# New orders of the same instructions on ScalarE, VectorE, POOL and SyncE in a graph-attention layer with layernorm

**Profile.** How to read it: one execution, slowest core, us unless ns; L and a number is a source line. 1 busy time by engine, 2 the same in 40 slices (tenths; PEclk the granted TensorE clock), 3 DMA queues, 4 the chain that set the end, 5 groups by cost and what they waited for, 6 DMA issues and landing times.

```text
span 119.2 us, 3410 instructions; the slowest of 8 cores (116.8 to 119.2 us)
## 1 busy us (share of the span) xinstructions
PE 110.1 (92%) x1458; PEld 87.1 (73%) x1458; DVE 76.8 (64%) x113; ACT 64.8 (54%) x107; POOL 49.8 (42%) x59
## 2 busy tenths in 40 slices
PE   7996999999999999999899999999999999797920
PEld 5753588888887888888587788878888787675920
DVE  0322849293938979529558998899967594705461
ACT  4205234828720076007859089825675879946961
POOL 1000000000000680399999969448946955030340
PEclk9999999999999999999999999999999999999998
DMA  2899998991000057971103013200115005350125
GB/s 75 176 215 298 294 279 293 271 247 61 0 0 5 5 93 138 371 276 50 47 19 74 0 30 92 67 0 5 47 46 160 19 5 154 91 203 13 75 88 176
DMA packets 9183, 13.60 MB, mean 114 GB/s; under 512 B 1360, under 2 KB 3920, under 8 KB 9168
## 3 DMA queue, kind: packets, MB, share of 16 engines
q1 hardware_dynamic: 8736, 12.99, 38.8%
q10 hardware_dynamic: 432, 0.39, 1.0%
HBM read 9.18 MB, written 2.10 MB: 95 GB/s over the span
## 4 chain that ended last, share of the span: by engine, by line
PE 58%; DMA 13%; POOL 11%; ACT 6%; issue 4%; DVE 3%; SPq 2%; POOLq 0%; DVEq 0%; ACTq 0%
PE ps_r L798 8%; PE ps_r L799 7%; PE ps_r L800 7%; DMA x_raw<-in_xT 7%; DMA resid<-in_x 6%; PE ps_s L880 5%; PE ps_r L920 5%; POOL x_raw L349 5%; PE ps_r L916 4%; PE ps_r L917 4%; PE ps_r L899 4%; PE ps_s L814 3%; PE ps_s L819 2%; PE ps_s L824 2%; ACT w_stage L464 2%
## 5 line engine op out<-in xcount | busy, mean ns | idle before, releaser
L342 POOL TENSOR_TENSOR x_raw<-x_raw,row_max 128x1024 f32<-128x1024 f32 x8 | 15.9, 1998 | 40.1 <-DVE row_max L639 40.1
L464 ACT COPY w_stage<-w_stage 32x512 f32<-32x512 f32 x32 | 19.7, 616 | 12.9 <-DVE w_stage L655 9.0
L349 POOL TENSOR_TENSOR x_raw<-x_raw,row_inv 128x1024 f32<-128x1024 f32 x8 | 15.2, 1904 | 0.0
L655 DVE STREAM_TRANSPOSE w_stage<-x_raw 128x1024 f32<-128x1024 f32 x8 | 9.8, 1228 | 8.0 <-POOL x_raw L349 8.0
L916 PE MATMUL ps_r<-wo_hi,oT_hi 128*128 128x512 f32 (+1 forms) x36 | 13.1, 371 | 0.8 <-ACT oT_hi L471 0.8
L454 ACT ACTIVATE x_raw<-x_raw 128x1024 f32<-128x1024 f32 x8 | 8.4, 1057 | 9.0 <-POOL x_raw L342 8.9
L917 PE MATMUL ps_r<-wo_lo,oT_hi 128*128 128x512 f32 (+1 forms) x36 | 12.9, 366 | 0.0
L798 PE MATMUL ps_r<-wv_hi,x_hi 128*128 128x512 f32 x32 | 12.9, 404 | 0.0
L799 PE MATMUL ps_r<-wv_lo,x_hi 128*128 128x512 f32 x32 | 12.5, 390 | 0.0
L800 PE MATMUL ps_r<-wv_hi,x_lo 128*128 128x512 f32 x32 | 12.5, 390 | 0.0
L358 POOL TENSOR_TENSOR resid<-resid,bo_rows 128x512 f32<-128x512 f32 x8 | 10.2, 1286 | 5.4 <-DMA resid<-in_x 5.4
(11 more groups left out here) (86 smaller groups left out, 225.5 us busy)
## 6 DMA issues: line engine op xcount, KB each, us to landing
resid<-in_x SPq DMA_DIRECT2D x4, 512.0 KB, 9.0
w_stage<-w_stage SPq DMA_DIRECT2D x32, 64.0 KB, 2.0
x_raw<-in_xT SPq DMA_DIRECT2D x7, 256.0 KB, 8.5
out<-resid SPq DMA_DIRECT2D x7, 256.0 KB, 2.0
w_stage<-in_Wk SPq DMA_DIRECT2D x4, 256.0 KB, 8.5
w_stage<-in_Wv SPq DMA_DIRECT2D x4, 256.0 KB, 6.9
x_raw<-in_Wo SPq DMA_DIRECT2D x4, 256.0 KB, 5.6
w_stage<-in_Wq SPq DMA_DIRECT2D x3, 256.0 KB, 8.8
```

Source lines behind the costliest of these rows:

```text
L342: nc.gpsimd.tensor_tensor(scores[p % SB], scores[p % SB], row_max[:, p % SB, :].unsqueeze(2).to_broadcast([P, HEADS, NODES]), ALU.subtract ...
L349: nc.gpsimd.tensor_tensor(scores[p % SB], scores[p % SB], row_inv[:, p % SB, :].unsqueeze(2).to_broadcast([P, HEADS, NODES]), ALU.mult).th ...
L464: nc.scalar.copy(probsT[p % 2][quadrant(b, h), h], blocksT[p % 2][quadrant(b, h), h]).then_inc(diag_copied, 1)
L655: nc.vector.transpose(blocksT[p % 2], scores[p % SB].rearrange("p j (h k) -> p h j k", h=2)).then_inc(blocksT_ready, 1)
```

**Starting point.**

| | before |
|---|---|
| median of 3 runs | 121.28 us |
| the profiled execution: its time / span of its slowest core | 121.06 us / 119.2 us |
| PE busy | 110.1 us (92%) |
| VectorE (DVE) busy | 76.8 us (64%) |
| ScalarE (ACT) busy | 64.8 us (54%) |
| POOL busy | 49.8 us (42%) |
| mean granted clock of TensorE on that core | 0.995 |

**Task.**

```python
q, k, v = heads(x @ Wq + bq), heads(x @ Wk + bk), heads(x @ Wv + bv)
scores = jnp.einsum('bhqd,bhkd->bhqk', q, k) * scale
scores = jnp.where(mask[:, None] == 0, -jnp.inf, scores)
attn = jax.nn.softmax(scores, axis=-1)
out = jnp.einsum('bhqk,bhkd->bhqd', attn, v)
out = out.transpose(0, 2, 1, 3).reshape(b, s, D_MODEL)
y = x + out @ Wo + bo
return (y - mean(y)) / sqrt(var(y) + 1e-05)      # layernorm over the 512 columns
```

**Patch.** Only the order of calls in the four lists is changed. No call is added, dropped or altered, and the list of TensorE stays. The calls that the prediction speaks of (a "+" line is where a call now stands):

```diff
 # ScalarE
             split_hi_first_chunk()
+            weight_hi("k", 0)
             split_hi(0, 1)
-            weight_hi("k", 0)
...
+            k_to_sbuf(4)
...
             exponential(0)
-            q_to_sbuf(4)
             exponential(1)
             k_to_sbuf(5)
+            q_to_sbuf(4)
+            exponential(2)
             q_to_sbuf(5)
-            copy_diagonal(0)
-            k_to_sbuf(6)
-            exponential(2)
             q_to_sbuf(6)
             exponential(3)
+            copy_diagonal(0)
             q_to_sbuf(7)
+            k_to_sbuf(6)
+            copy_diagonal(1)
             k_to_sbuf(7)
-            copy_diagonal(1)
-            copy_diagonal(2)
...
             sum_squares(4)
             attention_hi(6)
             attention_hi(7)
+            sum_squares(5)
+            normalise(3)
             normalise(4)
-            sum_squares(5)
+            normalise(5)
             bring_in_square_root()
             sum_squares(6)
-            normalise(5)
             normalise(6)
             last_deviation()
             scale_and_store_last_second_half()
 # VectorE
             split_lo(0, 1)
             weight_hi("q", 1)
+            weight_lo("k", 1)
+            split_lo(0, 2)
+            weight_lo("q", 1)
             weight_hi("q", 2)
-            weight_lo("q", 1)
-            weight_lo("k", 1)
-            weight_lo("k", 2)
+            split_lo(0, 3)
+            split_lo(1, 0)
             weight_hi("q", 3)
-            split_lo(0, 2)
-            split_lo(0, 3)
             weight_lo("q", 2)
...
             attention_lo(4)
             attention_lo(5)
             add_residual(4)
             v_to_sbuf(7)
+            add_residual(5)
             attention_lo(6)
-            add_residual(5)
             attention_lo(7)
 # POOL
             shift(0)
             shift(1)
+            shift(2)
+            divide(0)
+            shift(3)
+            divide(1)
             add_output_bias(0)
-            divide(0)
             add_output_bias(1)
-            shift(2)
+            divide(2)
+            divide(3)
...
             divide(6)
+            divide(7)
+            negate_mean(3)
             inverse_deviation(2)
-            negate_mean(3)
             inverse_deviation(3)
-            divide(7)
             negate_mean(4)
 # SyncE
+            store(0)
             transpose_across(4)
-            store(0)
             transpose_across(5)
-            store(1)
             transpose_across(6)
             transpose_across(7)
+            store(1)
             store(2)
```

More of the change, by code:

```diff
@@ L382, in _ @@
             shift(1)
+            shift(2)
+            divide(0)
+            shift(3)
+            divide(1)
             add_output_bias(0)
-            divide(0)
             add_output_bias(1)
-            shift(2)
+            divide(2)
+            divide(3)
             add_output_bias(2)
-            divide(1)
-            shift(3)
-            divide(2)
             add_output_bias(3)
             add_output_bias(4)
+            shift(4)
             add_output_bias(5)
-            divide(3)
-            shift(4)
             shift(5)
             add_output_bias(6)
-            add_output_bias(7)
[L399 to L407, removed]
+            divide(4)
+            negate_mean(0)
+            negate_mean(1)
+            inverse_deviation(0)
+            divide(5)
+            shift(6)
+            inverse_deviation(1)
+            shift(7)
+            negate_mean(2)
+            add_output_bias(7)
             divide(6)
+            divide(7)
+            negate_mean(3)
             inverse_deviation(2)
-            negate_mean(3)
             inverse_deviation(3)
-            divide(7)
             negate_mean(4)
+            negate_mean(5)
             inverse_deviation(4)
-            negate_mean(5)
+            inverse_deviation(5)
             negate_mean(6)
-            inverse_deviation(5)
             inverse_deviation(6)
@@ L511, in _ @@
             split_hi(0, 3)
+            split_hi(1, 0)
+            split_hi(1, 1)
             weight_hi("k", 2)
-            split_hi(1, 0)
             weight_hi("k", 3)
-            split_hi(1, 1)
+            weight_hi("v", 0)
             split_hi(1, 2)
+            weight_hi("v", 1)
+            q_to_sbuf(0)
             split_hi(1, 3)
-            weight_hi("v", 0)
-            weight_hi("v", 1)
+            q_to_sbuf(1)
+            weight_hi("o", 0)
+            weight_hi("o", 1)
+            weight_hi("o", 2)
             weight_hi("v", 2)
[L521 to L525, removed]
             q_to_sbuf(2)
             q_to_sbuf(3)
-            weight_hi("o", 2)
+            k_to_sbuf(4)
+            weight_hi("v", 3)
             weight_hi("o", 3)
-            k_to_sbuf(4)
             exponential(0)
-            q_to_sbuf(4)
             exponential(1)
             k_to_sbuf(5)
+            q_to_sbuf(4)
+            exponential(2)
             q_to_sbuf(5)
-            copy_diagonal(0)
-            k_to_sbuf(6)
-            exponential(2)
             q_to_sbuf(6)
             exponential(3)
+            copy_diagonal(0)
             q_to_sbuf(7)
+            k_to_sbuf(6)
+            copy_diagonal(1)
             k_to_sbuf(7)
-            copy_diagonal(1)
-            copy_diagonal(2)
             attention_hi(0)
@@ L547, in _ @@
             exponential(4)
+            copy_diagonal(2)
             exponential(5)
@@ L550, in _ @@
             sum_squares(0)
-            sum_squares(1)
             attention_hi(2)
             attention_hi(3)
+            sum_squares(1)
+            normalise(0)
             copy_diagonal(4)
             exponential(6)
-            normalise(0)
-            sum_squares(2)
+            normalise(1)
             copy_diagonal(5)
             exponential(7)
-            sum_squares(3)
-            normalise(1)
+            sum_squares(2)
             attention_hi(4)
             attention_hi(5)
+            copy_diagonal(6)
+            sum_squares(3)
+            copy_diagonal(7)
             normalise(2)
-            copy_diagonal(6)
-            normalise(3)
-            copy_diagonal(7)
             sum_squares(4)
@@ L703, in _ @@
             weight_hi("q", 1)
+            weight_lo("k", 1)
+            split_lo(0, 2)
+            weight_lo("q", 1)
             weight_hi("q", 2)
-            weight_lo("q", 1)
-            weight_lo("k", 1)
-            weight_lo("k", 2)
+            split_lo(0, 3)
+            split_lo(1, 0)
             weight_hi("q", 3)
-            split_lo(0, 2)
-            split_lo(0, 3)
             weight_lo("q", 2)
[L712 to L715, removed]
             transpose_biases()
             mark_missing_edges()
-            weight_lo("v", 1)
+            weight_lo("k", 2)
+            weight_lo("v", 0)
+            weight_lo("q", 3)
+            split_lo(1, 1)
+            split_lo(1, 2)
             weight_lo("k", 3)
-            split_lo(1, 2)
-            weight_lo("v", 2)
+            split_lo(1, 3)
+            first_k_to_sbuf(0)
+            first_k_to_sbuf(1)
             weight_lo("o", 0)
-            first_k_to_sbuf(0)
-            split_lo(1, 3)
-            first_k_to_sbuf(1)
             first_k_to_sbuf(2)
             first_k_to_sbuf(3)
+            weight_lo("v", 1)
+            weight_lo("v", 2)
             weight_lo("o", 1)
@@ L730, in _ @@
             mask_scores(1)
+            weight_lo("v", 3)
+            weight_lo("o", 2)
             find_max(0)
-            weight_lo("o", 2)
+            weight_lo("o", 3)
             find_max(1)
-            weight_lo("v", 3)
+            mask_scores(2)
+            mask_scores(3)
+            find_max(2)
             sum_rows(0)
-            weight_lo("o", 3)
+            find_max(3)
             sum_rows(1)
-            mask_scores(2)
-            find_max(2)
             transpose_blocks(0)
-            mask_scores(3)
-            find_max(3)
+            transpose_blocks(1)
             v_to_sbuf(0)
             sum_rows(2)
-            transpose_blocks(1)
+            sum_rows(3)
             transpose_blocks(2)
-            sum_rows(3)
             v_to_sbuf(1)
+            transpose_blocks(3)
             mask_scores(4)
+            find_max(4)
+            v_to_sbuf(2)
             mask_scores(5)
-            find_max(4)
             find_max(5)
-            v_to_sbuf(2)
-            transpose_blocks(3)
+            v_to_sbuf(3)
+            sum_rows(4)
             attention_lo(0)
@@ L757, in _ @@
             mask_scores(6)
+            add_residual(0)
+            sum_rows(5)
+            add_residual(1)
+            transpose_blocks(4)
             mask_scores(7)
[L759 to L762, removed]
             find_max(6)
-            sum_rows(5)
-            transpose_blocks(4)
             attention_lo(2)
             attention_lo(3)
+            transpose_blocks(5)
             find_max(7)
             v_to_sbuf(4)
-            transpose_blocks(5)
```

(6 more changed lines are left out.)

**Forecast.** PE was taken to bound the kernel, standing still only in short waits. The terms -1.2 + 0.2 + 0.9 - 0.7 + 0.4 gave -0.4 us, with slack 0.6 less: 120.7 us, range 119.6 to 121.6.

**Effect.** Change in run time: -0.71%.

| | before | after |
|---|---|---|
| time, median of 16 runs | 121.07 us | 119.94 us |
| ratio of after to before (95% interval) | | 0.9929 (0.9903 to 0.9955) |
| profiled execution: time / longest span | 121.06 / 119.2 us | 119.93 / 118.1 us |
| PE busy on that core | 110.1 us (92%) | 109.1 us (92%) |
| shortest and longest span of the 8 cores | 116.8 and 119.2 us | 117.1 and 118.1 us |

The account below looks back on a forecast made before the run.

Parts of the forecast that it names:

- The late wait for oT_lo: Late in the kernel: divides of pairs 6 and 7 ahead of layernorm steps stop the last transpose delaying oT_lo, 0.7 us won.
- The start: First chunks: splitting k's weights ahead of x's second chunk saves nearly all of PE's wait for them, 1.2 us.
- The 0.2 us feared for q's third low part: At the start: VectorE's new order makes that part wait for a second-group chunk, 0.2 us of PE lost.
- The middle: Before k job 7: k job 6's read-out behind q job 7's makes PE wait about 1.4 us, not 0.5; 0.9 lost.
- The earlier shifts and divides feed queues where PE doesn't wait, and bring nothing.: VectorE and POOL work of the other pairs: moving it earlier was claimed to gain nothing.
- The end: After the last matmul: normalise(3) and normalise(5) ahead of the square-root table make last_deviation 0.4 us later, despite an earlier add_residual(5).
- The rival: At the start: k's weights land no earlier than x's second chunk, 1.2 us isn't won, 122.0 us; no separate chance given.
- the late term: The 0.7 us forecast as won on PE's wait for oT_lo through the earlier divides of pairs 6 and 7.
- a slack of 0.2: Whole kernel: some of the forecast loss hidden by slack, taking the sum from 0.4 to 0.6 us less.

**Why the prediction came out nearly right in size, and which steps missed.**

The prediction was 0.6 us less than the kernel before, and 0.86 us was measured. **The main cause is the place of the last divide on POOL.** With divide(7) moved ahead of inverse_deviation(3) alone, in the kernel before, the time fell to 0.9932 of before (0.9890 to 0.9975), and PE's wait for oT_lo, the low part of the attention's output, was gone on all eight cores. The whole change measured 0.9929 in the first comparison. There the rest of the change came to nothing on the slowest core: PE began k job 7 at 57.68 us, and at 57.60 before, and 1.06 us was gained behind it.

- *The late wait for oT_lo, 0.7 us won.* The mechanism was right: no core waits for it after. It is the divide of pair 7 alone that comes ahead of more layernorm steps; the divide of pair 6, which the prediction named with it, has the same ones ahead of it as before. The size was too small: PE gained 0.66 us from the wait, 0.29 from the four matmuls behind it (0.91 us in place of 1.20), and 0.13 from the attention matmuls, together 1.08; the last of the three isn't shown to come from the divide.
- *The start: 1.2 us won by splitting k's first weights ahead of x's second chunk, and 0.2 lost by VectorE's new order.* The gain was sized too high. K's weights are split at 6.8 us in place of 10.6, but the first chunk of x came later in the execution profiled, and k's first chunk began only 0.65 us earlier. A wait that ends with a load differs from core to core: before, it was 0 to 1.5 us. The swap alone, in the kernel before, took 123.59 us against 123.61. The 0.2 us feared for q's third low part was seen on one core of eight (0.3 us), and as 0.9 to 1.6 us on three cores of another chip.
- *The middle: k job 7, which needs the bank of k job 6, waits 1.4 us in place of 0.5, as k job 6 is now read out behind q job 7.* That wait was right: it is 1.35 us on every core. With the two read-outs swapped back alone, it vanished on all eight. But the prediction charged 0.9 us to a start that would otherwise have come through. In the kernel before, k job 7 of the slow cores began at 57.3 to 57.7 us, held by the landing of the residual rows and a bias addition ahead of the first divide. The new order took this chain off the path and put a fixed wait there instead, so k job 7 of the slowest core begins at 57.68 us, 57.60 before. Start and middle together were forecast at 0.1 us won and measured 0.08 lost.
- *"The earlier shifts and divides feed queues where PE doesn't wait, and bring nothing."* This step failed for pair 0. PE did wait on that divide, by way of transpose, copy and the read-out of k job 6. With that divide put ahead of the bias addition, in the kernel before, no core waited for k job 6, where five of eight had with the old order on the same chip; the time of the slowest core still didn't fall (124.29 us against 123.20), and the granted clock of cores 0 to 3 was 0.950 there in place of 0.970. The chain of waits of before named the residual rows with 6% of the span, and the prediction didn't follow it.
- *The end, 0.4 us lost by two layernorm steps ahead of the square-root table.* The direction was right, the size wasn't: from the last addition to last_deviation it took 1.59 us, and 1.50 before. The table load moved up with the rest, and ScalarE came to sum_squares(6) early enough for all but 0.09.
- *The rival, 122.0 us if k's weights land no earlier than x's second chunk,* did not happen: on the slowest core they were being split at 6.79 us, and PE took them at 10.66.

That the sum came near is luck in part: the late term was 0.4 us too small and the loss at the end 0.3 too large, and against them stood start and middle, together 0.2 too hopeful, and a slack of 0.2 that no row carries.

Four cores got longer (core 0: 117.0 to 118.0 us) and the kernel still got faster. A fixed wait of 1.35 us for k job 6 has replaced one of 0 to 1.1, and only the longest core counts.

The gain isn't secure. On a chip where the granted clock was lower, the changed kernel measured 0.9992 of before (0.9958 to 1.0026), while the last divide moved alone measured 0.9932 there. With the read-out of k job 6 put ahead of that of q job 7 in the changed kernel, on another such chip, 122.50 us was measured against 123.61 of before.

**What to carry to other kernels.**

Follow the chain of the slowest core back to what really sets its marks before a gain at the start is added to the sum; a later mark that hangs on a load hands nothing on. In a list that runs strictly in order, put what frees a buffer ahead of what waits for newer work: k_to_sbuf(6) behind q_to_sbuf(7) makes PE wait 1.35 us for nothing. And before one engine's list is changed, look in the others' for what its calls wait for: the old place of one divide, with the new list of ScalarE, cost 7.9 us, while its new place with ScalarE's old list brought 0.7%.

**What the runs showed of the hardware.**

In the first comparison the granted clock is 1.00 in every stretch of PE's work from 0 to 114 us, on all cores, before and after. On the two chips of the experiments it fell to 0.81 for many microseconds at a time. With k's first weights split first, it was 0.81 on all four cores of die 0 from 24 to 30 us, while PE was busy all the time, and back at 1.00 on all four from 36 to 48 us, where PE was just as busy, with short matmuls and a projection. The Trainium skill, page "TensorE: Matmul & The Clock Gate", Part 1, tells of a peak-current limiter that takes a whole die to 13/16 of its clock and holds it there while the load lasts. The trace agrees on the level, 0.81 on each of the four cores. It doesn't agree on the holding: the clock came back with PE still busy, and in the two executions profiled for the first comparison it never fell before the end of PE's work, with PE 92% busy on the slowest core.

Matmuls right behind a wait of PE are slower: four took 1.20 us behind one of 0.66, and 0.91 with none, at a granted clock of 1.00. On all eight cores of the kernel before the four took 1.19 to 1.21 us.

PE's longest pause, 4.8 us with the last divide put back in the kernel after, was followed by a granted clock of 0.50 from 110 to 114 us.
